# A graph network kernel: finds at the head of TensorE's round, gathers confirmed one round on, the next unit scaled before the output

**Profiler page.** How to read it: one execution, slowest core, us unless ns; L and a number is a source line. 1 busy time by engine, 2 the same in 40 slices (tenths; PEclk the granted TensorE clock), 3 DMA queues, 4 the chain that set the end, 5 groups by cost and what they waited for, 6 DMA issues and landing times. The chain is left out here.

```text
span 2587.2 us, 29006 instructions
## 1 busy us (share of the span) xinstructions
PE 1591.2 (62%) x8238; PEld 1247.3 (48%) x8238; DVE 1316.3 (51%) x5333; ACT 739.4 (29%) x1866; POOL 1816.8 (70%) x1436
## 2 busy tenths in 40 slices
PE   2477756666655653333333333478999898984776
PEld 2365544444444443332333333355776676763554
DVE  4376445555555546555655556355443434331553
ACT  2345421111111102221222222244554434431333
POOL 6788787777777736788888887674667777766233
PEclk9777667777777775555555555799999889886878
DMA  8844333433333336977777776455555444543777
GB/s 274 279 79 75 73 62 71 80 73 70 68 68 68 76 76 166 265 204 194 215 197 193 210 196 156 102 148 145 101 103 91 83 79 86 90 82 52 237 242 244
DMA packets 319506, 347.73 MB, mean 134 GB/s; under 512 B 211532, under 2 KB 215890, under 8 KB 319350
## 3 DMA queue, kind: packets, MB, share of 16 engines
q1 hardware_dynamic: 195046, 274.16, 32.4%
q0 software_dynamic: 109760, 45.85, 18.8%
q10 hardware_dynamic: 14544, 25.90, 4.2%
HBM read 194.74 MB, written 151.03 MB: 134 GB/s over the span
## 5 line engine op out<-in xcount | busy, mean ns | idle before, releaser
L993 PE MATMUL bank<-h_e,same 128*128 128x64 f32 x1960 | 354.6, 361 | 433.0 <-DVE same L645 432.5
L993 PEld LDWEIGHTS bank<-h_e,same 128*128 128x128 f32 x1960 | 342.6, 273 | 440.9 <-ACT h_e L929 440.3
L486 POOL DMA_INDIRECT got<-in_x,x_rows x352 | 355.0, 1008 | 116.5 <-issue 102.1
L497 POOL DMA_INDIRECT out<-sums,dst_row x196 | 318.5, 1625 | 167.4 <-issue 68.8
L497 POOL DMA_INDIRECT att_sums<-sums,sum_row x196 | 314.7, 1606 | 128.9 <-ACT sums L866 75.6
L497 POOL DMA_INDIRECT agg_sums<-sums,dst_row x196 | 316.5, 1615 | 78.3 <-issue 59.8
L1090 PE MATMUL bank<-catT,w 128*128 128x512 f32 x490 | 281.2, 658 | 33.0 <-ACT catT L948 32.9
L1044 PE MATMUL bank<-ident,gT 128*128 128x128 f32 x196 | 51.2, 411 | 348.0 <-DVE gT L678 348.0
L948 ACT COPY catT<-bank 128x512 f32<-128x512 f32 x245 | 143.1, 584 | 420.0 <-PE bank L1072 417.4
L1107 PEld LDWEIGHTS bank<-w2r,gT 128*128 128x128 f32 x1568 | 221.1, 211 | 81.1 <-issue 81.1
L486 POOL DMA_INDIRECT got<-att_sums,src_key x196 | 211.8, 1081 | 62.0 <-issue 56.4
(11 more groups left out here) (126 smaller groups left out, 2775.6 us busy)
## 6 DMA issues: line engine op xcount, KB each, us to landing
att_sums<-work SPq DMA_DIRECT2D x49, 552.5 KB, 20.3
area<-att_sums SPq DMA_DIRECT2D x48, 544.0 KB, 6.7
agg_sums<-work SPq DMA_DIRECT2D x49, 520.0 KB, 3.0
key_row<-key_dram ACTq DMA_DIRECT2D x98, 256.0 KB, 4.0
area<-x_dram SPq DMA_DIRECT2D x97, 256.0 KB, 4.8
area<-agg_sums SPq DMA_DIRECT2D x97, 256.0 KB, 4.7
out<-area SPq DMA_DIRECT2D x97, 256.0 KB, 4.6
area<-in_x SPq DMA_DIRECT2D x48, 512.0 KB, 5.4
```

Source lines behind the costliest of these rows:

```text
L486: pool.indirect_dma_start(out=to, out_offset=None, in_=table, in_offset=bass.IndirectOffsetOnAxis(ap=row, axis=0)).then_inc(s, 16)
L497: pool.indirect_dma_start(out=table, out_offset=bass.IndirectOffsetOnAxis(ap=row_of(j), axis=0), in_=values[:, j, :], in_offset=None, comp ...
L993: ins = T.matmul(to[:, i * width:(i + 1) * width], same[b % 2][:, pieces(j) + i * P:pieces(j) + (i + 1) * P], values[:, j, :], start=(j == ...
```

**Old kernel.**

- median of 3 runs: 2596.71 us (2596.49 to 2600.18)
- profiled execution: 2589.04 us, its span 2587.2 us
- busy: PE, PEld: 1591.2 us (62%), 1247.3 us (48%)
- busy: VectorE (DVE): 1316.3 us (51%)
- busy: ScalarE (ACT): 739.4 us (29%)
- busy: GpSimd (POOL): 1816.8 us (70%)
- HBM: 194.74 MB read, 151.03 MB written

**Computes.**

```python
h = relu(layernorm(x))
# layer 0: attention sums by source node, edges (src, dst)
q, k, v = h[src] @ Wq, h[dst] @ Wk, h[dst] @ Wv            # 4 heads of 16
att = exp(clip(sum_head(q * k), -10, 10))
z   = segment_sum(att, src)
x   = x + segment_sum(att / (z[src] + 1e-8) * v, src)
h = relu(layernorm(x))
# layer 1: two SAGE convolutions, mean over incoming edges (by dst)
def sage(h, Wl, b, Wr):
    return segment_sum(h[src], dst) / max(count(dst), 1) @ Wl + b + h @ Wr
x = x + sage(relu(sage(h, W1l, b1, W1r)), W2l, b2, W2r)
```

**Change tried.** The finds (and the histogram's products) of a round move on TensorE from the end of its round to the head, ahead of the wait for `h_ready`; VectorE's seven picks, which stood at the end of its round, are put between its other work as three, two and two. The confirmation of a batch of gathered means on GpSimd moves from each even output round to the next odd one, and 30 batches instead of 27 are gathered before the first output scatter. On VectorE, `node_cat` no longer runs the output or message of an earlier unit between the centring and the scaling, but scales first; the output or message comes behind.

```diff
@@ -48,7 +48,7 @@
 KEPT = ROUNDS
 LAST = UNITS + 1 - DIRECT - KEPT
 NX = 6
-AHEAD = 27
+AHEAD = 30
 assert UNITS * UNIT + UTAIL * R8 == N
 
 
@@ -573,7 +573,7 @@
             pool.wait_ge(s_zo, 16)
             for i in range(ROUNDS):
                 b = AHEAD + i // 2
-                if i % 2 == 0 and b - 1 < ROUNDS:
+                if i % 2 and b - 1 < ROUNDS:
                     agg_batch_here(b - 1)
                 scatter_out(i)
                 if b < ROUNDS:
@@ -717,8 +717,10 @@
                     ins = V.tensor_scalar(lowT[r % 2][:, h, :], lo_row[r % 2], lane[:, h:h + 1], None, ALU.is_equal)
                 ins.then_inc(lowT_ready, 1)
 
-            def find(r):
-                for c in range(FIND_TILES * r, FIND_TILES * (r + 1)):
+            def find(r, those):
+                if not 0 <= r < FINDS:
+                    return
+                for c in (FIND_TILES * r + t for t in those):
                     dve.wait_ge(find_done, c + 1)
                     if c >= 2:
                         dve.wait_ge(found_read, c - 1)
@@ -731,9 +733,12 @@
                 dve.wait_ge(landed_of, landed)
                 pair = pair.rearrange("p j e d -> p (j e) d")
                 statistics(pair, 2 * TILES)
+                find(i - FIND_FROM, range(0, 3))
                 compare(i)
+                find(i - FIND_FROM, range(3, 5))
                 if i:
                     scores(i - 1)
+                find(i - FIND_FROM, range(5, FIND_TILES))
                 link(centre(pair, h_mid.rearrange("p j e d -> p (j e) d"), 2 * TILES))
                 dve.wait_ge(rstd_ready, i + 1)
                 scaled(h_mid.rearrange("p j e d -> p (j e) d"), h_pair.rearrange("p j e d -> p (j e) d"), 2 * TILES).then_inc(h_ready, 1)
@@ -744,8 +749,6 @@
                     low_bytes(i)
                 if i == HIST_ROUNDS:
                     split_hist()
-                if 0 <= i - FIND_FROM < FINDS:
-                    find(i - FIND_FROM)
                 if 0 <= i - FIND_FROM + 1 < FINDS:
                     transposed_low(i - FIND_FROM + 1)
             scores(ROUNDS - 1)
@@ -786,12 +789,11 @@
                 compare(b)
                 target(b)
 
-            def node_cat(s, meanwhile):
+            def node_cat(s):
                 dve.wait_ge(x1_in[s % NX], 16 * (s // NX + 1))
                 dve.wait_ge(rstd_ready, OUT + s)
                 statistics(xa[s % NX], R8)
                 link(centre(xa[s % NX], mid, R8))
-                meanwhile()
                 dve.wait_ge(rstd_ready, OUT + s + 1)
                 if s >= NB:
                     dve.wait_ge(catT_done, node_group(s - NB, 1) + 1)
@@ -827,18 +829,24 @@
             dve.wait_ge(sum_done, OUT)
             dve.wait_ge(s_z1, 16 * ROUNDS)
             dve.wait_ge(s_zo, 16)
-            node_cat(0, lambda: None)
+            node_cat(0)
             for s in range(DIRECT):
-                node_cat(s + 1, lambda: output_direct(s - 1) if s else None)
+                node_cat(s + 1)
+                if s:
+                    output_direct(s - 1)
             for i in range(KEPT):
-                node_cat(DIRECT + i + 1, lambda: output_direct(DIRECT - 1) if i == 0 else message(i - 1))
+                node_cat(DIRECT + i + 1)
+                if i:
+                    message(i - 1)
+                else:
+                    output_direct(DIRECT - 1)
                 equal(i)
             for f in range(LAST):
                 if f == 0:
                     message(KEPT - 1)
                 if f + 1 < LAST:
-                    node_cat(DIRECT + KEPT + f + 1, lambda: output_last(f - 1) if f else None)
-                else:
+                    node_cat(DIRECT + KEPT + f + 1)
+                if f:
                     output_last(f - 1)
             output_last(LAST - 1)
 
@@ -1037,6 +1045,10 @@
                     ins.then_inc(find_done, 1)
 
             for i in range(ROUNDS):
+                if 0 < i <= HIST_ROUNDS:
+                    build_hist(i - 1)
+                if 0 <= i - FIND_FROM < FINDS:
+                    find(i - FIND_FROM)
                 pe.wait_ge(h_ready, i + 1)
                 if i:
                     pe.wait_ge(hT_copied, i)
@@ -1049,10 +1061,6 @@
                 for j in range(TILES):
                     ins = T.matmul(QKV[:, j // 2, j % 2, :], hT[:, j * P:(j + 1) * P], wqkv[:], start=True, stop=True)
                 ins.then_inc(qkv_done, 1)
-                if 0 < i <= HIST_ROUNDS:
-                    build_hist(i - 1)
-                if 0 <= i - FIND_FROM < FINDS:
-                    find(i - FIND_FROM)
             sum_attention(ROUNDS - 1)
 
             for i in range(ROUNDS):
```

**Outcome.** New time over old: 0.9463, so faster.

The changed kernel took 2457.05 us (2456.22 to 2458.82) against 2596.6 us for the kernel before on the same chip: a ratio of 0.9463, 95% interval 0.9446 to 0.9479. That is 139.6 us less. The profiled execution has a span of 2455.8 us, 131.4 us less than the 2587.2 us before.

What follows compares the result with a forecast made beforehand. The prediction took GpSimd to set the pace in the attention and output stages: 2597 us less 38 (attention), 49 (output stage) and 10 (scaling first, 6 and 4) gives 2500 us, range 2455 to 2540.

Steps and rivals of the forecast that it cites:

- the term of 38 us: Attention stage, rounds with finds: with finds at the head and picks spread, GpSimd hardly waits for sums, about 38 us saved.
- the 17.4 us forecast for the opened loop: Attention stage: 8.4 us from `h_ready` to first pick plus about 9 us of VectorE work, under GpSimd's 18.1 us.
- Moving the histogram gives nothing: Histogram rounds before the find rounds: GpSimd never waits for sums there, so moving the histogram products saves nothing.
- 49 us forecast: Output stage: later confirmation and batches ahead give 499 us for 561 by GpSimd; TensorE's limit cuts 62 saved to 49.
- The three batches more ahead: Before the output scatters: twelve gathers of 1.3 us fit the 34.9 us in which GpSimd waits for the first sums.
- 6 us forecast at the first units: First units: scaling before the output lets TensorE's transposes start without VectorE's wait for the previous product, 6 us saved.
- In the last units I forecast 4 us: Last units: TensorE waited 42.4 us for VectorE, but transfers limit that stage too; scaling first saves 4 us.
- The way to a slower kernel: Output stage: denser work lowers TensorE's clock from 0.89 to about 0.72; without attention gain about 2650 us; slower 0.03.
- The forecast's step from a TensorE round of 9.4 to one of 12.6 us: Output stage: at a clock of about 0.72 TensorE's 9.4 us round becomes about 12.6, 55 us over 561.

**Why the forecast was right in its direction and too small.**

The change made the kernel 139.6 us faster (2596.6 to 2457.05 us). The forecast was 2500 us with a range from 2455 to 2540, so the time lies 2 us inside the range's edge, and the gain was put at 97 us.

**The main cause** is that GpSimd, which issues all gathers and scatters and sets the pace of both long stages, stopped waiting. In the attention stage, TensorE finding last in its round and VectorE picking last in its own made a loop of 20.4 us, while GpSimd's own work is 18.1 us a round. With the finds alone put back, the kernel takes 0.9724 of the time before instead of 0.9463: 68 us, half of the whole gain. In the output stage GpSimd waited in every second round for gathers it had just issued, 61.0 us in 22 rounds. The kernel with the new finds and the later confirmation, but the old order on VectorE and the old 27 batches ahead, has an output stage of 508.9 us for 564.2: 55 us. These two are nearly all.

**Attention stage: mechanism right, the term of 38 us too small by 28.** The loop was as forecast, and so was the bound behind it: without its waits for sums GpSimd took 17.9 us a round. (As GpSimd set the pace, the 17.4 us forecast for the opened loop can't be read.) The size was read from the waits up to 910 us, 43.2 us, but the stage ran on to 970 us: once the gathers are over, GpSimd needs only about 10 us per batch, and the last three batches came 20.4, 20.5 and 13.0 us after the ones before. To 975 us the waits are 75.6 us. The last attention scatter starts 66.3 us earlier, and that stays to the end. Both halves of the edit were needed: with the finds at the head but VectorE's picks in one block, the scatter starts 44 us earlier only. TensorE's clock was 0.73 there, so the 44 us don't come from the clock, while of the other 22 us a part may.

**Moving the histogram gives nothing: right.** With the histogram's products at the head and the finds put back, the stage ends at 968.18 us, for 968.92 before.

**Output stage: 49 us forecast, 51.6 measured from first to last scatter; the match is in part luck.** By GpSimd's rounds the forecast had 62 us and took 13 off, since TensorE, 97% busy at 9.7 us a round, would limit the stage. It did not. In both kernels the first rounds' sums came every 9.2 us, until all buffers for them were full; after that they lay ready about three rounds ahead, and in the changed kernel GpSimd never waited for them. Its own rounds with gathers took longer than the forecast's 10.3 us, 10.8 us on average ((2145.87 - 1735.51) / 38). In many of these rounds two of the four scatters took 1.85 to 1.9 us instead of 1.55 to 1.6; why, no run shows. Putting the confirmation back to the even round alone costs 35.5 us with 30 batches ahead and the new order on VectorE; with 27 and the old order it is worth 55 us. These are 19 and 22 batches, and with the new order a round without the wait is longer already, 10.8 us for 10.6. The forecast read 43.9 us of waits for gathers. Six more waits, 17.1 us, stood under ScalarE's sums, but these sums had been copied 19 to 36 us earlier and the waits came right behind a confirmation: they were for gathers too.

**The three batches more ahead: the step that failed.** The forecast had their twelve gathers fit into the 34.9 us in which GpSimd waited for the first sums. But the same change removed that wait: a unit on VectorE went from 6.47 to 4.80 us, the first sums were ready 139 us after the last first-layer scatter instead of 178 us, and GpSimd was then the last to be ready: its first scatter began 23.7 us after them. With 27 ahead and all else as changed, the scatters begin 19.3 us sooner and the output stage is only 2.8 us longer, because a round's two gathers mostly use time in which the next scatter must wait for the previous one to land anyway. The kernel took 2437.69 us, ratio 0.9421. The intervals of the two ratios overlap a little, so of the net gain, 11 us by the ratios and 16.5 by these stretches of the traces, the direction is likely and the size open; the earlier start is clear. With the old order on VectorE, 27 or 30 makes no difference (0.9532 and 0.9534).

**Scaling ahead of the output: 6 us forecast at the first units, 15.8 measured, 35 possible.** The idle time was read as TensorE's alone. The two engines waited for each other in every unit, 2.84 us and about 1.45 us, so opening the loop took 1.67 us off each of the units in front of the output scatters. How much arrives depends on GpSimd: 18 us by the ratios and 9 by the traces with 30 batches ahead (the old order alone restored), 29 us by the ratios with 27 (0.9532 less 0.9421). In the last units I forecast 4 us and the stretch became 1.5 us longer, with 201 to 208 us over all runs. The 42.4 us of TensorE's waits for VectorE there didn't set the pace: with the new order TensorE is idle for 39.8 us all the same, and VectorE's waits for transfers went from 24.6 to 92.8 us.

**The way to a slower kernel did not come.** It needed TensorE's clock to fall to about 0.72 in the output stage; it was 0.92 to 0.98 over its first 400 us. (The forecast's step from a TensorE round of 9.4 to one of 12.6 us doesn't come out in proportion to the clock: 9.4 us at full clock would be 13.1 at 0.72, and 9.4 us at 0.89 would be 11.6.) In the find rounds the clock even rose, from 0.75 to 0.84, and with the picks in one block it was 0.73 again.

The sum along the traces, in the order finds (the attention stage), confirmation (the output stage), order on VectorE (35.5 us of earlier start less 6.5 us of a longer output stage, with 27 ahead), batches ahead: 66.8 + 55.3 + 29.0 - 16.5 = 134.6 us, for a difference of the two spans of 131.4 us. The remaining 3 us are within the differences between runs in stretches whose code is the same (667.3 to 673.1 us in the first-layer stage).

**What to carry to other kernels.**

When an engine paces a stage, sum its waits to its own last instruction of that stage: at the end, where its work per round shrinks, the loop behind it shows in full. A list of prefetches sized to fill a known wait must be sized again in the same change that removes the wait. A wait put down to one engine may be for another: look when the named engine had finished, and if that was long before, look for the transfer that ended last. Put work that two engines hand back and forth through two buffers at a place where neither yet waits for the round's other chain, and spread one side's part between its other work.

**What the runs showed of the hardware.**

- Gathers put between scatters were nearly free. A batch's four scatters take about 7.4 us to issue, and the next batch waits for them to land; without gathers a batch took 9.6 us, of which 2.4 us is this wait (the rows below name nothing for it; at the end of the attention stage, three such waits, 8.4 us, are put down to the landing):

```profile
2213.98 1.55 POOL L497 DMA_INDIRECT out<-sums,dst_row  x1 [2.41 <-issue]
...
2219.55 1.55 POOL L497 DMA_INDIRECT out<-sums,dst_row  x1 [0.31 <-issue]
2223.50 1.55 POOL L497 DMA_INDIRECT out<-sums,dst_row  x1 [2.39 <-issue]
```

  With two gathers of 1.3 us in between, rounds took 10.1 us at best and 10.7 to 10.8 on average. Six more such rounds cost 2.8 us between two traces, and six times 1.1 us is 6.6 by the averages, where their twelve gathers take 15 us ahead. The Trainium skill, DMA: Bandwidth & Descriptors, Anatomy of one DMA, puts a fixed part of about 2.0 us on a transfer issued by GpSimd, most of it the receipt of the last write; the 2.4 us here agree in size.
- Spreading VectorE's seven picks of a round, three, two and two, kept TensorE's clock at 0.84 over the find rounds; the same picks in one block gave 0.73, with TensorE then standing 4.9 us in a row in each round for the next `h`, where with the picks spread its waits were 1.6 and 2.5 us on average. I had expected the block to cost nothing.
